# Four DMAs for the sums of each pass, a first pair centred tile by tile, and a last bank held in two

### Which function is being tuned?

```python
h = jnp.maximum(_layernorm(x, axis=-1), 0.0)                  # x: 4096 x 256
support = jnp.concatenate((adj @ h, adj, L0_gnn_x), axis=1)   # adj: 4096 x 4096, support: 4096 x 4608
out = x + (support @ L0_gnn_weight + L0_gnn_bias)             # 4096 x 256, all float32
```

### What does the change do?

The first pair of x is centred, transposed, rectified and projected tile by tile; its x still comes in one DMA. The first block of xg is rounded by an ACTIVATE of its own. VectorE takes xg's first low part after pair 1's centring instead of before its moments. Warm-up matmuls go from 10 to 8, the gap filler from 2 to 1, and a second filler of 1 follows the first projection. E is sent in four DMAs, one for each block, and its last two additions change places. In the last chunk the bank C22 is closed a chunk earlier and added with the bias while the rest runs; its last share is summed in two half-width pieces in the banks BG and BF, which VectorE adds and SyncE stores separately.

```diff
-WARMUP = 10
-WARM_GAP = 2
+WARMUP = 8
+WARM_GAP = 1
...
+END = ((0, C11, slice(0, G)), (1, C12, slice(0, G)), (2, C21, slice(0, G)), (3, BG, slice(0, G // 2)), (3, BF, slice(G // 2, G)))
...
-            for j in range(4):
-                sp.wait_ge(complete, (PASSES - 1) * 4 + j + 1)
-                sp.dma_start(out[PASSES - 1, :, j], res[:, j]).then_inc(tail_stored, 16)
-            sp.wait_ge(tail_stored, 16 * 4)
+            for i, (j, _, n) in enumerate(END):
+                sp.wait_ge(complete, (PASSES - 1) * 4 + i + 1)
+                sp.dma_start(out[PASSES - 1, :, j, n], res[:, j, n]).then_inc(tail_stored, 16)
+            sp.wait_ge(tail_stored, 16 * len(END))
...
+            def send_order(p):
+
+                pool.wait_ge(e0_ready, p)
+                yield 0
+                for j, n in ((2, 2), (1, 3), (3, 4)):
+                    pool.wait_ge(epart, 4 * (p - 1) + n)
+                    yield j
+
 
             for p in range(PASSES - 1):
                 pool.wait_ge(out_filled, 16 * (p + 1))
                 if p:
-                    pool.wait_ge(epart, 4 * p)
-                    pool.dma_start(out[p], E[p][:], accum_op=ALU.add).then_inc(e_stored, 16)
-                    pool.wait_ge(e_stored, 16 * p)
+                    for j in send_order(p):
+                        pool.dma_start(out[p, :, j], E[p][:, j], accum_op=ALU.add).then_inc(e_stored[j], 16)
+                    for j in range(4):
+                        pool.wait_ge(e_stored[j], 16 * p)
...
-            pool.wait_ge(epart, 4 * (PASSES - 1))
-            pool.dma_start(res[:], S[:], accum_op=ALU.add).then_inc(e_stored, 16)
+            for j in send_order(PASSES - 1):
+                pool.dma_start(res[:, j], S[:, j], accum_op=ALU.add).then_inc(e_stored[j], 16)
...
+                    nc.scalar.activation(aH[:, 0, 0:1], raw[:, 0, 0:1], ACT.Copy).then_inc(xg0H_ready, 1)
+                    b = slice(1, 2)
...
+            def h_high_first():
+                act.wait_ge(hT00_ready, 1)
+                nc.scalar.activation(hH[:, 0, :, 0:P], hT[0][:, :, 0:P], ACT.Relu).then_inc(hH00_ready, 1)
+                act.wait_ge(hT_ready, 1)
+                nc.scalar.activation(hH[:, 0, :, P:2 * P], hT[1][:, :, P:2 * P], ACT.Relu).then_inc(hH_ready, 1)
...
-                else:
-                    act.wait_ge(e_stored, 16 * p)
                 for j in range(4):
+                    if p:
+
+                        act.wait_ge(e_stored[j], 16 * p)
...
+            def centre_first():
+
+                dve.wait_ge(x_loaded[0], 16)
+                nc.vector.bn_stats(bn[:, 0, 0, :], X[:, 0, 0]).then_inc(bn00_ready, 1)
+                nc.vector.bn_stats(bn[:, 0, 1, :], X[:, 0, 1]).then_inc(bn_ready, 1)
+                dve.wait_ge(bn00_ready, 1)
+                nc.vector.bn_aggr(mv[:, 0, 0, :], bn[:, 0, 0, :]).then_inc(mv00_ready, 1)
+                dve.wait_ge(mv00_ready, 1)
+                nc.vector.tensor_scalar(xc[:, 0, 0], X[:, 0, 0], mv[:, 0, 0, 0:1], None, ALU.subtract).then_inc(xc00_ready, 1)
+                dve.wait_ge(bn_ready, 1)
+                nc.vector.bn_aggr(mv[:, 0, 1, :], bn[:, 0, 1, :]).then_inc(mv_ready, 1)
+                dve.wait_ge(mv_ready, 1)
+                nc.vector.tensor_scalar(xc[:, 0, 1], X[:, 0, 1], mv[:, 0, 1, 0:1], None, ALU.subtract).then_inc(xc_ready, 1)
...
+            def h_low_first():
+                for k, high, done in ((0, hH00_ready, hL00_ready), (1, hH_ready, hL_ready)):
+                    n = slice(k * P, (k + 1) * P)
+                    dve.wait_ge(high, 1)
+                    nc.vector.scalar_tensor_tensor(out=hL[:, 0, :, n], in0=hT[k][:, :, n], scalar=0.0,
+                                                   in1=hH[:, 0, :, n].bitcast(f32), op0=ALU.max, op1=ALU.subtract)\
+                        .then_inc(done, 1)
...
                 nc.vector.tensor_tensor(E[p][:, 2], acc[:, BG], E[p][:, 1], ALU.add).then_inc(epart, 1)
                 dve.wait_ge(epart, n + 2)
+                nc.vector.tensor_tensor(E[p][:, 1], acc[:, BE], E[p][:, 1], ALU.add).then_inc(epart, 1)
                 nc.vector.tensor_tensor(E[p][:, 3], acc[:, BE], E[p][:, 2], ALU.add).then_inc(epart, 1)
-                nc.vector.tensor_tensor(E[p][:, 1], acc[:, BE], E[p][:, 1], ALU.add).then_inc(epart, 1)
 
             def finish_last():
                 dve.wait_ge(bias_loaded, 16)
-                dve.wait_ge(e_stored, 16 * (PASSES - 1))
-                for j in range(4):
-                    bank_done(PASSES - 1, j)
-                    nc.vector.scalar_tensor_tensor(out=res[:, j], in0=acc[:, C11 + j], scalar=bias_s[:, j % 2:j % 2 + 1],
-                                                   in1=res[:, j], op0=ALU.add, op1=ALU.add).then_inc(complete, 1)
-
-            moments(0)
-            centre(0)
+
+                done = 4 * first_group(CHUNKS - 1)
+                dve.wait_ge(summed, done)
+                dve.wait_ge(e_stored[3], 16 * (PASSES - 1))
+                nc.vector.scalar_tensor_tensor(out=res[:, 3], in0=acc[:, C22], scalar=bias_s[:, 1:2], in1=res[:, 3],
+                                               op0=ALU.add, op1=ALU.add).then_inc(plain_done, 1)
+                for i, (j, bank, n) in enumerate(END):
+                    dve.wait_ge(summed, done + i + 1)
+                    if j < 3:
+                        dve.wait_ge(e_stored[j], 16 * (PASSES - 1))
+                        nc.vector.scalar_tensor_tensor(out=res[:, j], in0=acc[:, bank], scalar=bias_s[:, j % 2:j % 2 + 1],
+                                                       in1=res[:, j], op0=ALU.add, op1=ALU.add).then_inc(complete, 1)
+                    else:
+                        dve.wait_ge(plain_done, 1)
+                        nc.vector.tensor_tensor(res[:, j, n], acc[:, bank, n], res[:, j, n], ALU.add).then_inc(complete, 1)
+
+            centre_first()
             dve.wait_ge(w1H_ready, 1)
             nc.vector.tensor_tensor(w1L[:], w1raw, w1H[:].bitcast(f32), ALU.subtract).then_inc(w1L_ready, 1)
+            h_low_first()
             invert(0)
-            h_low(0)
             dve.wait_ge(w3H_ready, 1)
             nc.vector.tensor_tensor(V[:, :, PAIRS, 1, :], w3raw, V[:, :, PAIRS, 0, :].bitcast(f32), ALU.subtract)\
                 .then_inc(w3L_ready, 1)
-            xg_low(0)
             moments(1)
             centre(1)
+            xg_low(0)
...
+            def sum_end(c):
+
+                g = first_group(c)
+                pe.wait_ge(aL_ready, 2 * g + 2)
+                pe.wait_ge(epart, 4 * (PASSES - 1))
+                for j, bank, n in END:
+                    rows, nh = j // 2, j % 2
+                    for kh in range(2):
+                        high, low = of_v(c, kh, nh)
+                        b = block_of(c, kh, rows)
+                        nc.tensor.matmul(acc[:, bank, n], high, high_of(g)[:, b, n], start=j == 3 and kh == 0, stop=False)
+                        nc.tensor.matmul(acc[:, bank, n], low, high_of(g)[:, b, n], start=False, stop=False)
+                        last = nc.tensor.matmul(acc[:, bank, n], high, low_of(g)[:, b, n], start=False, stop=kh == 1)
+                    last.then_inc(summed, 1)
...
+            def transpose_first():
+
+                for k, ready, done in ((0, xc00_ready, hT00_ready), (1, xc_ready, hT_ready)):
+                    pe.wait_ge(ready, 1)
+                    for f in range(FH):
+                        last = nc.tensor.transpose(hT[k][:, f, k * P:(k + 1) * P], xc[:, 0, k, f * P:(f + 1) * P], ident[:])
+                    last.then_inc(done, 1)
...
                 if s == 0:
+                    pe.wait_ge(hH00_ready, 1)
                     pe.wait_ge(w1L_ready, 1)
+                else:
+                    pe.wait_ge(hH_ready, s + 1)
...
-            transpose(0)
+            transpose_first()
 
             for _ in range(WARM_GAP):
                 nc.tensor.matmul(vP[1][:, 0, 0:P], ident[:], ident[:], start=True, stop=True)
...
+                elif c == CHUNKS - 1:
+                    sum_end(c)
```

More of the change, by code:

```diff
@@ L139, in build @@
         raw_loaded = [sem(f"raw_loaded{i}") for i in range(4)]
+        bn00_ready, mv00_ready, xc00_ready = sem("bn00_ready"), sem("mv00_ready"), sem("xc00_ready")
+        hT00_ready, hH00_ready, hL00_ready, xg0H_ready = sem("hT00_ready"), sem("hH00_ready"), sem("hL00_ready"), sem("xg0H_ready")
+        plain_done = sem("plain_done")
         xg_half_loaded, res_loaded = sem("xg_half_loaded"), sem("res_loaded")
@@ L159, in build @@
         out_stored, tail_stored, out_filled = sem("out_stored"), sem("tail_stored"), sem("out_filled")
-        e_stored = sem("e_stored")
+        e_stored = [sem(f"e_stored{j}") for j in range(4)]
         block = ctx.enter_context(nc.Block())
@@ L383, in _ @@
             deviation(0)
-            h_high(0)
+            h_high_first()
             act.wait_ge(w3_loaded, 16)
@@ L632, in sum_half @@
                 ready = 2 * g + (kh + 1 if c == 0 else 2)
```

(23 more changed lines are left out.)

### What did one profiled run look like?

How to read it: one execution, slowest core, us unless ns; L and a number is a source line. 1 busy time by engine, 2 the same in 40 slices (tenths; PEclk the granted TensorE clock), 3 DMA queues, 4 the chain that set the end, 5 groups by cost and what they waited for, 6 DMA issues and landing times.

```text
span 398.0 us, 4942 instructions
## 1 busy us (share of the span) xinstructions
PE 391.9 (98%) x1831; PEld 325.5 (82%) x1831; DVE 343.7 (86%) x390; ACT 210.5 (53%) x208; POOL 60.7 (15%) x149
## 2 busy tenths in 40 slices
PE   8999999999999999999999999999999999999996
PEld 7888888888888888888888888888888888888884
DVE  4999989888768799999998679999998589999943
ACT  4546453543635657548554655646655544754800
POOL 2539452543600000000000000000000100000000
PEclk9999999999999999999999999999999999999999
DMA  7957664864625996754789984554799974465134
GB/s 248 413 211 296 222 252 183 309 259 173 239 105 189 352 263 259 259 203 165 227 320 291 259 324 159 217 211 138 286 329 296 238 298 148 170 233 220 76 66 145
DMA packets 16567, 92.06 MB, mean 231 GB/s; under 512 B 1904, under 2 KB 1904, under 8 KB 7024
## 3 DMA queue, kind: packets, MB, share of 16 engines
q1 hardware_dynamic: 15120, 80.48, 54.4%
q0 software_dynamic: 1136, 10.49, 10.9%
q10 hardware_dynamic: 288, 0.79, 0.7%
HBM read 84.41 MB, written 9.44 MB: 236 GB/s over the span
## 4 chain that ended last, share of the span: by engine, by line
PE 91%; DVE 5%; issue 2%; ACT 1%; POOL 0%; DVEq 0%; POOLq 0%
PE acc L605 28%; PE acc L606 28%; PE acc L609 28%; PE acc L715 1%; PE acc L696 1%; PE acc L710 1%; PE acc L711 1%; PE acc L721 1%; DVE bn L459 1%; DVE aL L441 1%; DVE vf L496 1%; DVE xc L474 1%; DVE aL L453 1%; DVE hL L483 0%; DVE mv L468 0%
## 5 line engine op out<-in xcount | busy, mean ns | idle before, releaser
L605 PE MATMUL acc<-aH,V 128*128 128x512 f32 x436 | 172.0, 395 | 0.0
L606 PE MATMUL acc<-aH,V 128*128 128x512 f32 x436 | 170.7, 392 | 0.0
L441 DVE TENSOR_TENSOR aL<-raw,aH 128x2048 fp32r<-128x2048 f32 (+1 forms) x67 | 137.2, 2071 | 11.5 <-ACT aH L313 11.5
L313 ACT ACTIVATE aH<-raw 128x2048 fp32r<-128x2048 f32 (+1 forms) x67 | 116.5, 1742 | 32.2 <-PE acc L609 31.7
L609 PE MATMUL acc<-aL,V 128*128 128x512 f32 x436 | 125.7, 391 | 0.0
L609 PEld LDWEIGHTS acc<-aL,V 128*128 128x128 f32 x436 | 81.8, 188 | 18.2 <-DVE aL L441 0.3
L606 PEld LDWEIGHTS acc<-aH,V 128*128 128x128 f32 x436 | 81.9, 188 | 16.9
L605 PEld LDWEIGHTS acc<-aH,V 128*128 128x128 f32 x436 | 81.9, 188 | 16.9
L447 DVE TENSOR_TENSOR aL<-S,aH 128x2048 fp32r<-128x2048 f32 x27 | 61.7, 2287 | 9.1 <-ACT aH L321 9.1
L319 ACT ACTIVATE aH<-S 128x1024 fp32r<-128x1024 f32 x27 | 28.7, 1063 | 66.4 <-PE acc L609 47.7
L430 DVE TENSOR_TENSOR S<-raw 128x1024 f32<-128x1024 f32 x27 | 33.1, 1225 | 3.2 <-DVE aL L447 0.9
(11 more groups left out here) (68 smaller groups left out, 297.2 us busy)
## 6 DMA issues: line engine op xcount, KB each, us to landing
raw<-adj SPq DMA_DIRECT2D x64, 1024.0 KB, 5.1
out<-res POOLq DMA_DIRECT2D x5, 1024.0 KB, 8.2
X<-xn SPq DMA_DIRECT2D x16, 256.0 KB, 5.2
w2s<-w SPq DMA_DIRECT2D x16, 256.0 KB, 2.8
raw<-xg SPq DMA_DIRECT2D x3, 1024.0 KB, 4.7
res<-xt POOLq DMA_DIRECT2D x1, 1024.0 KB, 7.7
res<-S POOLq DMA_DIRECT2D x1, 1024.0 KB, 7.0
out<-res SPq DMA_DIRECT2D x4, 256.0 KB, 2.5
```

The source lines that it names most:

```text
L313: nc.scalar.activation(high_of(g)[:, 0:blocks], raw_of(c)[:, 0:blocks], ACT.Copy).then_inc(aH_ready, 2)
L441: nc.vector.tensor_tensor(low_of(g)[:, 0:blocks], raw_of(c)[:, 0:blocks], high_of(g)[:, 0:blocks].bitcast(f32), ALU.subtract).then_inc(aL_ ...
L605: nc.tensor.matmul(acc[:, bank], weights[0], high_of(g)[:, b], start=first, stop=False)
L606: return nc.tensor.matmul(acc[:, bank], weights[1], high_of(g)[:, b], start=False, stop=False)
```

### How long did it take before?

| | value |
|---|---|
| time, median of 3 runs | 401.21 us (400.66 to 401.93) |
| profiled execution, own time | 400.38 us |
| its span in the trace | 398.0 us |
| TensorE (PE) busy | 391.9 us, 98%, 1831 matmuls |
| VectorE (DVE) busy | 343.7 us, 86% |
| ScalarE (ACT) busy | 210.5 us, 53% |
| granted TensorE clock | 1.0 of full speed |

### What was expected?

TensorE's matmuls were taken to fill nearly the whole span, VectorE pacing the front, so only the two ends could move. Front 0.3, halved addition 0.35 and smaller store 0.2 sum to 0.85 us: 401.21 becomes 400.3 us, range 399.4 to 401.3.

### What happened to the run time?

New time over old: 0.9968, so close to no change.

| | before | changed |
|---|---|---|
| median of 14 runs each | 400.59 us | 399.56 us (398.77 to 400.11) |
| ratio of the times | 1 | 0.9968, 95% interval 0.9959 to 0.9978 |
| profiled execution, own time | 400.38 us | 399.80 us |
| its span | 398.0 us | 398.0 us |
| own time less span, median of all runs | 2.38 us | 1.80 us |

The changed kernel is faster by 0.32%, 1.28 us (0.0032 x 400.6). The medians as such differ by 1.03 us. The table before the change has 401.21 us, the median of 3 runs; over 14 runs the same kernel takes 400.59.

What follows compares the result with a forecast made beforehand.

Steps and rivals of the forecast that it cites:

- The store ends with the span, at 398.0, and the sum counts from there: Kernel's end: last matmul ends at 394.28, a full bank's addition takes 0.75 us, the store ends with the span at 398.0.
- The last addition is halved: 0.35 us: Kernel's end: VectorE's addition of half a bank takes near 0.4 us instead of 0.75, 0.35 us saved.
- The last store has half the bytes: 0.2 us: Kernel's end: the last store carries half the bytes, for which 0.2 us was allowed.
- Cutting the DMA of the sums in four is worth nothing: Kernel's end: the 7.63 us wait for the sums ends earlier, but later banks never waited for it; worth nothing.
- The front: 0.7 us of lead, 0.3 left: Kernel's start: w3's low part starts about 0.7 us sooner; xg's second half, landing at 11.13, leaves 0.3 us.
- the moved low part of xg: Kernel's start: xg's first low part behind pair 1's centring makes the low terms wait once, hidden by xg's second half.
- The strongest way to a slower time, VectorE's chain pushed back by 1.5 us: Kernel's start: late xg low part and extra hand-overs delay VectorE by 1.5 us, unabsorbed: 402.2 us; slower had chance 0.10.

### Why was the prediction right in its direction and wrong in its size?

The change made the kernel faster by 0.32% (400.59 to 399.56 us, ratio 0.9968; 1.28 us by the ratio, 1.03 us by the medians). The largest single share, 0.58 us, lies outside the span of the trace: the execution's own time stands 2.38 us above its span before and 1.80 after. Of the rest, 0.52 us lies between the last matmul and the span's end: VectorE's last addition ends 0.33 us sooner after the last matmul (0.46 for 0.79 us), and the last store is done 0.19 us sooner after it. The prediction gave 0.85 us and held a difference within 0.3% (0.54) likelier than a faster kernel (0.36).

- *The store ends with the span, at 398.0, and the sum counts from there.* This is the step that failed. The sum had no term for the time outside the span, though it stood in the table before as 2.4 us; it fell by 0.58 us, more than any term of the sum. Semaphore counts behind the span place 0.38 us of it. In the kernel before these counts pause until 1.04 us after the span's end, in the changed one until 0.67 us, and the last count comes at 2.31 and at 1.93 us. The pause stands in all three traces with an instruction DMA 1.65 us behind the span's end (the kernel before, the same with eleven unused semaphores, the same with twelve idle memsets on GpSimd) and in none of the other eight. But the pause is over before that DMA starts, and with only the first pair's part of the change a DMA of that queue ran 1.16 us behind the span without the pause. So waiting for that DMA is not what makes it; what does stays open. The other 0.20 us is found only where GpSimd's program had a further instruction DMA shortly before the end: with the sums in four DMAs alone (1.80 us outside), in the whole change (1.80), and, 0.17 us of it, with the twelve idle memsets (2.21). The memsets left the last count at 2.31 us, so this part is not behind the span's end, and its place stays open. The eleven unused semaphores left the time outside at 2.38. The Trainium skill (Runtime: NRT & Kernel Launch, Instruction fetch mechanics) says that the code is streamed by DMA in 16 KiB blocks and that crossing a block is "mostly hidden". Queue q8 agrees on the block (14 DMAs, 0.23 MB); queue q14 moved about 8 KB each (9 DMAs, 0.07 MB). No record here shows an engine that waits for one of these DMAs.

- *Is the time outside worth its 0.58 us?* In the sum it is: a time is its span and what lies outside. But no experiment with this part alone got faster. With the sums in four DMAs alone it fell by the same 0.58 us, the median span grew by 0.7, and the ratio was 1.0001 (0.9979 to 1.0022); with the memsets the ratio was 0.999 (0.9969 to 1.0011).

- *The last addition is halved: 0.35 us.* Right: 0.75 became 0.42 us, 0.33 less; the half-width matmuls at the end cost about 0.07 us more than the full ones.

- *The last store has half the bytes: 0.2 us.* The amount came out (from VectorE's end to the span's end 2.93 became 2.74 us), the reason is not confirmed. With the last bank in halves but the sums in one DMA the wait for the last store was 2.3 us, against 2.2 in the kernel before; it was 1.9 us only when the sums went in four DMAs as well and the stores were not bunched.

- *Cutting the DMA of the sums in four is worth nothing.* Alone no worth was seen (ratio 1.0001). Within the change it probably has one. The new plain pass over the last bank needs the sums before the first bank can be added. With one DMA it waited until 390.56 us, the stores bunched (the five were issued within 3.06 us, for 4.15 with four DMAs), the last wait was 2.8 us, and the whole change with the sums still in one DMA measured 0.9994 (0.9977 to 1.001) against 0.9968 (0.9959 to 0.9978) with four. The same kernel with idle waits that moved its instruction DMA 2.5 us earlier had bunched stores too, a last wait of 2.2 us and a ratio of 0.9982, but the same median (400.31 and 400.32 us). And the whole change, sends included, with only xg's first low part back in its old place, measured 0.9986. So the wait for the sums and the bunching are shown; what they cost in time is not.

- *The front: 0.7 us of lead, 0.3 left.* The lead was there (0.61 us at w3's low part), and a load did bound it, but one that the sum had not counted: pair 1's x, for which VectorE stood idle 1.17 us. In the four traces in which VectorE waited for it, it went on between 8.47 and 9.59 us, and chunk 1's low part started between 16.88 and 17.67 us; in the five traces whose front is as before, between 16.95 and 17.15. So no trace shows the 0.3 us. That TensorE waits for the moved low part of xg was seen (1.43 us in the changed kernel), and hidden as forecast: with the first pair's part alone the last matmul ended at 394.21 us with that low part moved and at 394.25 without, against 394.28 in the kernel before. These two kernels measured 0.9968 and 0.9979, of which 0.37 us were outside the span; the rest of these ratios is not explained by any record.

- *The strongest way to a slower time, VectorE's chain pushed back by 1.5 us.* It did show, at 0.4 us in the changed kernel, where x came late; it was too small to turn the result.

The sum as measured: 0.58 outside the span and 0.33 - 0.07 + 0.19 = 0.45 from the last matmuls to the span's end, 1.03 us, beside 1.03 us by the medians and 1.28 by the ratio. The difference between these two, a quarter of a microsecond, is within the intervals, and so would be the 0.3 us of the front: they reach 0.1 to 0.22% to each side, 0.4 us and more. That the forecast came as near as 0.85 us is in part luck: the 0.3 us that no trace shows stood in for part of the 0.58 us that it left out. Its level of 400.3 us (401.21 - 0.85 is 400.36) is 0.74 above the measured 399.56, of which 0.62 is its starting point, 401.21 from three runs where fourteen gave 400.59.

### What carries over to other kernels?

Take the difference between an execution's time and its span as a quantity of its own and compare it before and after, since here it held about half of the gain; then check that the span has not grown by as much. Compare the median spans of many runs as well, not only those of two profiled executions. At the end of a kernel judge the pieces together: an addition moved forward is worth its time only if its data has landed. At the start, before counting a lead, look at which load is still in flight for the next step; a lead that ends in a load pays by that load's scatter.

### What did the runs show of the hardware?

- Twelve memsets on an engine that had nothing left to do shortened the time outside the span by 0.17 us (2.38 to 2.21); the ratio of the times was 0.999 (0.9969 to 1.0011), so the whole time is not shown to have moved.
- Behind the span's end the last semaphore count came after 2.31 us in three kernels and after 1.92 to 1.96 us in eight; the difference is one pause, until 1.04 instead of 0.67 us after the span's end.
- One instruction DMA of about 8 KB took 0.3 to 0.7 us in the other kernels (3.8% to 8.7% of 16 engines' half microsecond), the 0.7 among five bunched stores, and 1.0 us (12.6%) in one kernel just behind the last of five bunched stores. The wait for the last store was then 2.3 and 2.8 us.
- The stores of 128 KB and of 256 KB took the same median time from issue to landing in the changed kernel, 2.5 us (two and three stores). The very last store took 2.28 us with 128 KB in the changed kernel and 2.50 us with 256 KB in the kernel before. The Trainium skill (DMA: Bandwidth & Descriptors, Anatomy of one DMA) gives a DMA on GpSimd's path some 2 us that do not depend on its size, most of it the receipt of the write; these stores went out on SyncE, and their times fit a duration that is mostly fixed.
